# A two-layer masked attention kernel: the first and the last unit reworked, the residual of layer 0 added by DVE from PSUM

### Which function is being tuned?

```python
h = relu(layernorm(x))
q, k, v = heads(h @ w_qkv0)
o = softmax(where(adj == 0, -inf, q @ k.T / sqrt(32))) @ v
o = o @ w_proj + b_proj
x = x + o + (layernorm(o) * gamma + beta)
h = relu(layernorm(x))
q, k, v = heads(h @ Wq + bq), heads(h @ Wk + bk), heads(h @ Wv + bv)
o = softmax(q @ k.T / sqrt(32) + (1 - adj) * -1e9) @ v
out = x + (o @ Wo + bo)
```

### Which lines change?

The diff does six things. (1) The first unit: GpSimd calls multiply and power once on constants (`warm`), PE runs 18 and 14 matmuls on an identity (`keep_warm`), the four q/k projection tiles go to four different banks, ACT makes the high part of the second weights and copies the turned masks, the statistics of the second unit are taken after the mask's step, and the bias join moves into the first full step. (2) The last unit: DVE halves the exponentials of all 8 heads, PE sums and spreads the rows in one matmul against ones, DVE takes reciprocals of the spread rows (512 columns, in halves for the odd heads), and the output projection goes to four banks of its own, with one addition a tile and two stores. (3) In layer 0 the residual and beta + bias are joined on GpSimd beforehand, and DVE adds the projection from PSUM to them; GpSimd's addition of 128x1024 goes. (4) Layer 1's v copies go from ACT to DVE. (5) `LAID_BY` has one T less in layer 0, eleven as before in layer 1, 8 less in the last unit. (6) Many extras have new places.

```diff
-QK_HIGH_AT = ((3, 0), (3, 3), (4, 1), (5, 0))
-QK_LOW_AT = ((3, 0), (4, 0), (4, 2), (5, 1))
+QK_HIGH_AT = ((3, 0), (3, 3), (4, 1), (4, 3))
+QK_LOW_AT = ((3, 1), (4, 0), (4, 2), (5, 1))
-SUMS_AT = (2, 0)
+SUMS_AT = (1, 3)
+LAST_HALF_AT = ((2, 1), (2, 2), (3, 0), (3, 3), (4, 3), (5, 3), (6, 3), (7, 3))
+LAST_RECIP_AT = (6, 1)
+LAST_SPREAD_AT = (5, 2)
-FINISH_AT = ((7, 0), (7, 2))
+FINISH_AT = ((7, 1), (7, 2))
-EVEN_EVICT_AT = (7, 1)
-V_EVICT_AT = ((6, 0), (6, 1))
+EVEN_EVICT_AT = (7, 2)
+V_EVICT_AT = ((5, 2), (6, 1))
-EVEN_MAX_AT = (6, 2)
-EVEN_NEGATE_AT = (6, 2)
+EVEN_MAX_AT = (6, 3)
+EVEN_NEGATE_AT = (6, 3)
-STATS_AT = ((2, 2), (2, 2))
+STATS_AT = ((2, 1), (3, 0))
-RESULT_STATS_AT = ((0, 2), (1, 2))
-RESULT_MOMENTS_AT = (1, 3)
-V_BY_VECTOR = (0, 0)
+RESULT_STATS_AT = ((0, 3), (1, 1))
+RESULT_MOMENTS_AT = (1, 2)
+V_BY_VECTOR = (0, 1)
...
-LAID_BY = ('TSSSTSSSSTSTTSSTTSTSSSTSSTSTTTTT', 'SSSTSSSSSSTTSSTSTSTTSSSTSSTSSSTT', 'SSSTTTTTTTTTTTTTTTTTTTTTTTTTTTTT')
+LAID_BY = ('TSSSTSSSSTSTTSSTTSTSSSTSSTSTTSTT', 'TSSSTSSSSSTTSSTSTSTTSSSTSTSSSSST', 'SSTTSTTSTTSTTSTTSTTSTTSTTSTTSTTT')
...
+            pool.tensor_tensor(warm[:], eps[:], minus_one[:], ALU.mult).then_inc(warmed, 1)
+            pool.wait_ge(warmed, 1)
+            pool.tensor_tensor(warm[:], eps[:], minus_half[:], ALU.pow).then_inc(warmed, 1)
...
-                    if s == 2 and t.has(-2) and t.layer(-2) == 0:
-                        bias_residual(t, -2)
-                        need(pool, proj_done, t.count(2, -1))
-                        need(pool, res_biased, t.count(2, -1))
-                        both = x_res[t.parity(-2)]
-                        pool.tensor_tensor(both[:], both[:], proj[:], ALU.add).then_inc(res_added, 1)
...
-                    if s == 3 and t.has(-1) and t.layer(-1):
+                    if s == 4 and t.has(-1) and t.c <= LAST:
                         bias_residual(t, -1)
...
+                        if t.c == -2 and (s, q) == CENTRE_AT[0]:
+                            act.wait_ge(w_loaded[1], 16)
+                            nc.scalar.activation(w_hi[1][:], w_in[1], ACT.Copy, scale=W_SCALE).then_inc(w_high, 1)
+                            copy_masks()
...
+                    need(dve, res_biased, t.count(2, -1, k + 1))
+                    res = x_res[t.parity(-1)][:, tiles, :]
+                    nc.vector.tensor_tensor(res, bank, res, ALU.add).then_inc(res_added, 1)
+
                     need(dve, result_done, t.count(1, -1))
                     nc.vector.tensor_tensor(proj[:, tiles, :], bank, twice(bias_o[0]), ALU.add).then_inc(proj_done, 1)
...
+            def halve_last(h):
+
+
+                need(dve, prob_done, 32 * LAST + 4 * h + 4)
+                need(dve, denom_ready, LAST)
+                nc.vector.tensor_tensor(last_half[h // 4][:, h % 4, :, :], prob[:, h, 0:2, :], prob[:, h, 2:4, :], ALU.add
+                                        ).then_inc(last_half_done, 1)
+
+            def reciprocals_last(g, columns):
+
+                need(dve, sums_spread[g], 1)
+                need(dve, heads_done, 2 * LAST - 1 + g)
+                nc.vector.reciprocal(recip[g][:, columns], score_q[g][:, columns]).then_inc(last_recip[g], 1)
...
+            def finish_last():
+
+                normalise_last_even()
+                for n in range(2):
+                    columns = slice(n * DIM, (n + 1) * DIM)
+                    reciprocals_last(1, columns)
+                    normalise_last_odd(n, columns)
+                for n in range(TILES):
+                    add_last(n)
...
+            def keep_warm(count):
+
+                wide = ident_b[:, :].unsqueeze(1).to_broadcast([PARTS, TILES, PARTS])
+                for _ in range(count):
+                    nc.tensor.matmul(work[0][:].rearrange("p (t n) -> p t n", t=TILES), ident_b[:], wide, start=True, stop=True)
...
+            def spread_sums(g):
+
+                need(pe, last_half_done, 4 * g + 4)
+
+                need(pe, max_done, 32 * UNITS)
+                for i in range(2):
+                    for j in range(4):
+                        last = nc.tensor.matmul(score_q[g][HEAD * j:HEAD * (j + 1), :], ones_f[:, 0:HEAD],
+                                                last_half[g][:, j, i, :], start=(i == 0), stop=(i == 1))
+                last.then_inc(sums_spread[g], 1)
+
+            def project_last(half):
+
+                for n in range(TILES):
...
+            def finish_last(t):
+
+                times_v(t, -1, 1, 0)
+                spread_sums(1)
+                times_v(t, -1, 1, 1)
+                project_last(0)
+                project_last(1)
```

More of the change, by code:

```diff
@@ L34 @@
 UNITS = 2 * BATCH
+LAST = UNITS - 1
 TILES = TOKENS // PARTS
@@ L119, in by_vector @@
 def by_vector(t, h):
-    return t.c == UNITS - 1 and h >= 4
+    return t.c == LAST or (t.c == LAST - 1 and h == HEADS - 1)
 def pattern(t):
-    return LAID_BY[2 if t.c == UNITS - 1 else t.layer(0)]
+    return LAID_BY[2 if t.c == LAST else t.layer(0)]
 def laid_by(t, n):
@@ L221, in low, with qk_bank @@
             return qk_parts[:, 2 * (m // 2) + 1, m % 2, :]
+        def qk_bank(t, m):
+            return (score_k + [pv])[m] if t.c == -2 else work[m % 2]
         def heads_of(t, d, g):
@@ L261, in build @@
         work = [ps(f"work{n}") for n in range(2)]
+        last_out = (work[1], work[0], score_k[0], score_k[1])
         adj_loaded, consts_loaded = sem("adj_loaded"), sem("consts_loaded")
@@ L375, in turn_sums, with load_residual @@
                     sp.dma_start(recip[g][:, :], rows).then_inc(recip_spread[g], 16)
[L377 to L383, removed]
+            def load_residual(t, d):
+                n = t.parity(d)
+                need(sp, stored[n], 16 * (t.unit(d) // 2))
+                b = t.unit(d) - BATCH * t.layer(d)
+                src = x1 if t.layer(d) else x
                 sp.dma_start(x_res[n][:], tokens(src, b)).then_inc(res_loaded[n], 16)
@@ L408, in step @@
                     place_max(t, 0, 1)
-                if t.has(-1) and t.layer(-1):
-                    load_residual(t)
-                if t.has(-1):
+                if t.has(-1) and t.c <= LAST:
+                    load_residual(t, -1)
+                if t.has(-1) and t.c <= LAST:
                     turn_sums(t)
+                if t.c == LAST:
+                    load_residual(t, 0)
                 if t.has(2):
@@ L427, in step @@
                     store_result(t, -2)
-                if t.has(-1) and t.layer(-1) == 0:
-                    load_residual(t)
-                if t.has(-1) and t.layer(-1):
+                if t.has(-1) and t.layer(-1) and t.c <= LAST:
                     store_result(t, -1)
@@ L449, in _ @@
             run_steps(step)
-            for n in range(2):
-                sp.wait_ge(stored[n], 16 * (UNITS // 2))
+            n, dst = LAST % 2, tokens(out, BATCH - 1)
+            for k in range(2):
+                tiles = slice(2 * k, 2 * k + 2)
+                sp.wait_ge(tile_added, 2 * k + 2)
+                sp.dma_start(dst[:, tiles, :], x_res[n][:, tiles, :]).then_inc(stored[n], 16)
+            sp.wait_ge(stored[1 - n], 16 * (UNITS // 2))
+            sp.wait_ge(stored[n], 16 * (UNITS // 2 + 1))
         @block.gpsimd
         def _(pool):
-            for n, m in enumerate((ident_f, ident_b, ident_h)):
+            for n, m in enumerate((ident_f, ident_b)):
                 pool.memset(m[:], 0.0).then_inc(zeroed, 1)
@@ L502, in bias_residual @@
                     tiles = x_res[n][:, 2 * k:2 * k + 2, :]
-                    add = twice(bias_o[1] if t.layer(d) else beta_b)
+                    add = twice(bias_o[1] if t.layer(d) else bias_res)
                     pool.tensor_tensor(tiles, tiles, add, ALU.add).then_inc(res_biased, 1)
@@ L609, in step @@
                                 need(act, pv_done, t.count(4, -1, 2 * (s // 4 + 1)))
-                                need(act, half_done, t.count(8, -1, s + 1))
+                                if t.c == LAST and s == HEADS - 1:
+                                    need(act, late_half_done, 1)
+                                else:
+                                    need(act, half_done, t.count(8, -1, s + 1))
                             nc.scalar.activation(prob[:, s, q, :], score_k[(4 * s + q) % K_BANKS][:], ACT.Exp,
@@ L718, in finish_0 @@
                 need(dve, scaled_done, t.count(2, -2, k + 1))
+                need(dve, res_added, t.count(2, -2, k + 1))
                 tiles = slice(2 * k, 2 * k + 2)
@@ L781, in work_of, with sum_late @@
                     take_projection(t, 0)
-            def sum_last(t, h):
+            def sum_late(h):
                 half = x_in[:].rearrange("p t d -> p (t d)").rearrange("p (t n) -> p t n", t=2)
[L786 to L794, removed]
+                need(dve, prob_done, 32 * (LAST - 1) + 4 * h + 4)
+                nc.vector.tensor_tensor(half, prob[:, h, 0:2, :], prob[:, h, 2:4, :], ALU.add).then_inc(late_half_done, 1)
```

(87 more changed lines are left out.)

127 lines of the change are left out of this document (95 added, 32 removed).

### Where does the old version spend its time?

The page is one execution under the profiler, slowest core; times in us unless marked ns, Lnnn a source line. Parts: engine busy times, 40 slices in busy tenths (PEclk is TensorE's granted clock), DMA queues, the critical chain, the costliest instruction groups (busy, mean ns, idle before and its releaser), DMA issues.

```text
span 1385.0 us, 25072 instructions
## 1 busy us (share of the span) xinstructions
PE 1303.2 (94%) x7497; PEld 578.0 (42%) x7497; DVE 1126.1 (81%) x3027; ACT 1154.9 (83%) x2127; POOL 1154.2 (83%) x795
## 2 busy tenths in 40 slices
PE   4899999999999999999999999999999999999983
PEld 2334444444444444444444444444444444444322
DVE  4877889889889889889888988788888888777741
ACT  2398988889888888888899899999999999998840
POOL 4088799999999999999999998888988888888770
PEclk9899999999999999999999999999999999999997
DMA  5322233442333442332343333344333333432111
GB/s 171 87 63 67 67 90 89 108 108 64 89 95 85 103 108 71 89 95 81 100 107 80 94 109 86 97 108 108 83 77 97 100 89 98 108 92 73 38 47 62
DMA packets 103751, 124.06 MB, mean 90 GB/s; under 512 B 19648, under 2 KB 69824, under 8 KB 103616
## 3 DMA queue, kind: packets, MB, share of 16 engines
q1 hardware_dynamic: 103616, 122.46, 33.2%
HBM read 54.00 MB, written 17.30 MB: 51 GB/s over the span
## 4 chain that ended last, share of the span: by engine, by line
PE 78%; DVE 8%; ACT 5%; issue 4%; DMA 3%; POOL 2%; SPq 0%; DVEq 0%; ACTq 0%; POOLq 0%
PE pv L873 16%; PE score_k L849 14%; PE score_q L859 14%; PE work L908 11%; PE work L920 6%; PE score_k L848 5%; PE work L886 4%; PE work L936 4%; DVE unused L667 3%; DVE x_res L721 2%; ACT prob L611 2%; PE work L893 2%; DMA recip<-recip_rows 2%; ACT centred L578 1%; PE work L928 1%
## 5 line engine op out<-in xcount | busy, mean ns | idle before, releaser
L667 DVE CUSTOM_DVE_ANT_0 unused<-score_q,mask_q 128x512 bf16<-128x512 f32 x1024 | 682.6, 685 | 175.8 <-PE score_q L859 172.8
L611 ACT ACTIVATE prob<-score_k 128x512 f32<-128x512 f32 x1024 | 587.6, 591 | 123.6 <-PE score_k L849 120.3
L484 POOL TENSOR_TENSOR half_sum<-prob 128x1024 f32<-128x1024 f32 x252 | 603.4, 2394 | 53.6 <-ACT prob L611 31.0
L488 POOL TENSOR_TENSOR prob_sum<-half_sum 128x512 f32<-128x512 f32 x252 | 336.5, 1335 | 89.1 <-PE work L886 71.7
L849 PE MATMUL score_k<-stack 97*128 97x512 f16 x1024 | 391.0, 382 | 10.6 <-ACT score_k L587 7.1
L859 PE MATMUL score_q<-stack 96*128 96x512 f16 x1024 | 391.4, 383 | 9.4 <-DVE row_max L667 5.7
L587 ACT ACTIVATE score_k<-mask_k 128x512 f32<-128x512 bf16 x590 | 352.3, 601 | 17.7
L873 PE MATMUL pv<-prob,v 128*32 128x512 f32 x2048 | 247.7, 602 | 2.8 <-DVE x_res L699 2.8
L849 PEld LDWEIGHTS score_k<-stack 97*128 97x128 f16 x1024 | 99.6, 97 | 172.4 <-issue 82.8
L848 PE MATMUL score_k<-mask_k,ident_b 128*128 128x512 bf16 x434 | 165.5, 381 | 1.8 <-ACT prob L611 1.7
L859 PEld LDWEIGHTS score_q<-stack 96*128 96x128 f16 x1024 | 100.7, 98 | 131.4 <-DVE row_max L667 43.6
(11 more groups left out here) (84 smaller groups left out, 1453.8 us busy)
## 6 DMA issues: line engine op xcount, KB each, us to landing
stack<-qk_parts SPq DMA_DIRECT2D x384, 128.0 KB, 2.4
x_in<-x SPq DMA_DIRECT2D x32, 512.0 KB, 6.9
recip<-recip_rows SPq DMA_DIRECT2D x64, 256.0 KB
x_res<-x SPq DMA_DIRECT2D x32, 512.0 KB, 5.4
x<-x_res SPq DMA_DIRECT2D x16, 512.0 KB, 3.3
out<-x_res SPq DMA_DIRECT2D x16, 512.0 KB, 3.2
prob<-w_qkv SPq DMA_DIRECT2D x2, 768.0 KB, 7.8
prob<-adj SPq DMA_DIRECT2D x1, 1024.0 KB, 8.3
```

Source lines behind the costliest of these rows:

```text
L484: pool.tensor_tensor(half_sum[:], prob[:, h, 0:2, :], prob[:, h, 2:4, :], ALU.add).then_inc(half_done, 1)
L488: pool.tensor_tensor(prob_sum[:, h, :], half_sum[:, 0, :], half_sum[:, 1, :], ALU.add).then_inc(sum_done, 1)
L611: nc.scalar.activation(prob[:, s, q, :], score_k[(4 * s + q) % K_BANKS][:], ACT.Exp, scale=1.0 / (ROOT * S_SCALE)).then_inc(prob_done, 1)
L667: nc.vector.tensor_tensor_reduce(out=unused[:, q % 2, :], in0=score_q[q % 2][:], in1=mask_q[:, q, :], scale=1.0, scalar=-3.0e38, op0=ALU.a ...
```

### What were the times without the change?

| | before |
|---|---|
| time, median of 3 runs | 1384.97 us (1384.77 to 1385.15) |
| profiled execution: its own time, its span | 1386.8 us, 1385.0 us |
| PE busy | 1303.2 us (94%) |
| DVE busy | 1126.1 us (81%) |
| ACT busy | 1154.9 us (83%) |
| GpSimd (POOL) busy | 1154.2 us (83%) |
| PE busy from 0 to 60 us, from 1345 to 1385 us | 36.4 us, 19.2 us |

### What happened to the run time?

Run time went up by 1.5%.

| | before | after |
|---|---|---|
| time, median of 4 | 1385.06 us (1384.77 to 1387.72) | 1406.85 us (1405.15 to 1408.92) |
| ratio | | 1.0154, 95% interval 1.0132 to 1.0175 |
| span of the profiled execution | 1385.0 us | 1403.4 us |
| PE busy | 1303.2 us | 1326.4 us |
| DVE busy | 1126.1 us | 1187.0 us |

What follows compares the result with a forecast made beforehand. TensorE was taken to set the pace in the middle (busy 94%), chains of waits the ends. First unit -9.5, last unit -18.5 and -3, middle -3.5, +5 and -1 sum to -30.5 us: 1354 us, range 1344 to 1366.

Steps and rivals of the forecast that it cites:

- the sum for the middle: Units between the two ends: mask matmul minus 3.5 us, DVE's residual addition plus 5, v copies minus 1.
- one mask matmul less: Layer 0: PE loses one mask matmul of 0.22 us a unit, minus 3.5 us in all.
- DVE's residual addition ahead of the copy PE waits for: Layer 0: DVE adds the residual before the copy that frees PE's bank, plus 5 us.
- layer 1's v copies on DVE: Layer 1: v copies on DVE relieve ACT, minus 1 us.
- The rival that was named: Layer 0: DVE's additions delay PE 22 us, the tail gives back 10, ending at 1387 us; chance of slower 0.02.
- The last unit: Kernel's end: 15 us after the last exponential, minus 18.5, and minus 3 for PE's waits inside the last step.
- The reciprocal of 256 columns: Last unit: DVE's reciprocal costs about 2.4 us, twice on the chain.
- The first unit: Kernel's start: power, projection, mask copies and weight rounding, and maxima together give about minus 9.5 us.
- an early dummy call of GpSimd's power: First unit: a dummy call hides about 2.5 us of the first power's 3.16 us.
- the projection: First unit: dummy matmuls and banks without eviction waits bring 24 matmuls from 8.29 to about 5.3 us, minus 3.
- the clock in the first maxima: First unit: the maxima start without the half clock of 30 to 40 us, minus 1.5 us.

Runs made afterwards that it cites:

- the early places back: The changed kernel with the seven tables of the early slots (projections' evictions, sums, statistics, turned high half) as before; 1363.56 us.
- the late places back: The changed kernel with the six tables of the last slots (last additions, even maxima, scaling, evictions of pv and v) as before; 1378.51 us.

### Why was the prediction wrong?

**The measured outcome has one main cause.** The steps of layer 0 grew by 3.2 us, and 2.8 us of that came with the new places of the small extras, which moved DVE's instructions with two SBUF inputs at the end of a step under GpSimd's wide additions: the last five of a step took 9.15 us, against 7.05 before and 6.99 with the places put back. With the thirteen tables of places put back and all else as changed, the kernel took 1356.2 us instead of 1406.9 (0.9769 of the kernel before, 0.9749 to 0.9789). With GpSimd's pairwise sums of layer 0 cut to 64 of 512 columns (those denominators are then not the reference's), and the new places kept, it took 1356.3 us and those five 3.43 us; in the changed kernel no other engine waited for GpSimd in units 4 to 13, so the trace shows no other way in which the lighter GpSimd could have helped.

**How it works.** In units 3 to 29 there are 114 such DVE instructions. Over 0.8 us took 93 of them in the changed kernel, 68 in the kernel before and 80 with the old places in the changed one; each of these met a wide GpSimd operation at its start and ended about 0.55 us behind that operation. The number alone does not set the time: with seven of the thirteen tables put back 96 took over 0.8 us and the kernel 1363.6 us, since the five at the end of a step took 7.05 us there. The Trainium skill, in the page "SBUF — State Buffer", section "Who interferes with whom", states that a DVE instruction with two SBUF inputs contends with a GpSimd instruction that reads SBUF, through a shared pair of ports that one of them holds for its whole instruction. By that rule, DVE waits out GpSimd's instruction and the loss depends on the moment of meeting; the traces agree for the wide additions, with 0.68 us alone and up to 2.6 us caught. They do not for GpSimd's instructions on 4 columns, which read SBUF as well: the 33 DVE instructions that began beside one in the kernel before took at most 0.69 us. The end of a layer-0 step holds five such instructions between DVE's row maxima, and PE waits behind DVE there: for the copy that frees its bank (1.9 us a step in the changed kernel, 0.8 before) and for the maxima (1.2 us a step, 0.04 before). PE's idle time explains 2.1 of the 3.2 us; stretches at half clock (below) another 0.5, and the rest was not traced.

**The step that failed** was the sum for the middle. It had three terms: one mask matmul less (-3.5 us), DVE's residual addition ahead of the copy PE waits for (+5 us), layer 1's v copies on DVE (-1 us). The new places were listed in the change, and it put them at nothing without a reason. Layer 0 with the change of layer measured +45.6 us. The term that it did price was priced at the wrong cause: DVE's addition put alone into the kernel before gave 1386.3 us (0.9991, 0.9978 to 1.0004), and taking the additions out of the changed kernel, so that the residual of layer 0 lacks the projection, gave 1405.7 us. It costs next to nothing either way (about 0.4 us a step in the changed kernel, which the clock took back), although DVE's busy time goes up by 1.8 us a step in the kernel before. The rival that was named, 22 us from these additions, had the right side and the wrong mechanism. (Its sum also seems to count the 5 us of the forecast twice: 1354 - 5 + 22 + 10 gives 1381 us, not 1387.) The warning stood in the trace of before: products by gamma that took 1.65 us on average where the same shape from PSUM took 0.69.

**The mask matmul** was forecast at -3.5 us. With the old mask pattern of layer 0 the changed kernel took 1409.0 us instead of 1406.9 (the ranges of the runs overlap), and its steps were 44.44 instead of 44.42 us: it was worth next to nothing while PE waited for DVE.

**The last unit** was sized well. From the last exponential to the end it took 12.5 us (forecast 15, before 33.6), the last unit's own step 4.2 us less (forecast 3). The reciprocal of 256 columns was forecast at 2.4 us and took 1.75.

**The first unit** was forecast at -9.5 us and gave -2.2. The first term that failed is 2.5 us from an early dummy call of GpSimd's power, whose 3.16 us were read as the cost of a first call. In the changed kernel the early dummy power took 1.02 us, and the real one still 3.24. Its timeline shows another reason:

```profile
6.77 0.96 DVE L678 TENSOR_SCALAR w_hi<-prob 128x1536 f16<-128x1536 f32 x1
6.86 0.93 POOL L501 TENSOR_TENSOR var_eps<-moments,eps 128x4 f32<-128x4 f32 x1 [3.44 <-DVE moments L702]
7.76 1.76 DVE L687 SCALAR_TENSOR_TENSOR w_lo<-prob,w_hi 128x1536 f16<-128x1536 f32 x1
7.87 3.24 POOL L504 TENSOR_TENSOR rstd<-var_eps,minus_half 128x4 f32<-128x4 f32 x1
9.84 1.23 DVE L925 TENSOR_SCALAR mask_q<-prob 128x2048 bf16<-128x2048 f32 x1 [0.32 <-DMA prob<-adj]
```

The power ends at 11.11 us, 0.04 us after DVE's mask conversion, and the addition ahead of it 0.06 us after DVE's `w_hi`; in the kernel before the same two ends lie 0.03 and 0.05 us apart. Here GpSimd is the one that seems held. That reading rests on the traces alone.

The second is the projection, forecast at 3 us less. Its 24 matmuls took 7.3 us (16.56 to 23.83 us), 1.0 less than before. TensorE's granted clock in the changed kernel (start:end, length, busy times, PEclk third from the end):

```profile
13.70:20.50 6.80, 5.90 (x18) 3.02 (x19) 1.94 (x3) 1.85 (x4) 6.68 (x2) 0.50 0.32 95
20.50:34.20 13.70, 9.67 (x57) 4.91 (x55) 7.38 (x22) 7.66 (x11) 3.92 (x6) 1.00 0.42 93
34.20:44.40 10.20, 8.08 (x19) 2.71 (x20) 8.60 (x27) 0.60 (x1) 0.00 (x0) 0.50 0.35 84
```

The 18 dummy matmuls ended at 8.49 us and PE then idled 5.3 us up to its first real work; the projection began at the half level, 1.2 GHz, with its matmuls 0.43 us apart until 20 us (until 23 us before). The first score matmul came 3.9 us sooner (30.3 against 34.2 us). The third is the clock in the first maxima, forecast at 1.5 us less: they did not escape the half level, which returned from 34.2 to 44.4 us (before it lasted from 30.3 to 47.4).

The lead of 3.9 us shrank before the clock fell. The change takes the second unit's statistics after the mask's step, and PE now waits for them right after its first score matmul:

```profile
27.15 1.56 POOL L501 TENSOR_TENSOR var_eps<-moments,eps 128x4 f32<-128x4 f32 x1 [6.38 <-issue]
32.52 0.66 PE L1005 MATMUL work<-ident_f,centred 128*128 128x128 f32 x4 [1.82 <-ACT centred L610]
```

The second score matmul came at 33.0 us against 35.5, so 1.4 us of the lead were gone. The GpSimd addition in the first line took 1.56 us where the same one takes 0.20 in the kernel before; it ended 0.06 us after DVE's second `w_lo`, and so again seems held. At 44.6 us the lead was 2.8 us, so the half level took nothing more from it, and where the last 0.7 us went was not followed.

**With the places of before** the rest of the change takes 1356.2 us, and the forecast was 1354. By its trace the first unit gave -2.0 us (forecast -9.5), layer 0 and the change of layer +3.2, units 18 to 30 -6.2 (together -3.0, forecast +0.5 for the middle in all), the last unit -4.0 and the end -21.1 (forecast -21.5 together). The total agrees because terms that missed cancel: the first unit gave 7.5 us too little, the middle and the end 7 us too much. And that agreement does not save the prediction, since the places decided the sign.

### What carries over to other kernels?

A place in an engine's program is a price of its own: when DVE runs instructions with two SBUF inputs beside long GpSimd additions that read SBUF, check in the timeline which of them meet before and after, and above all those that PE waits behind, since moving small operations by a slot or less can cost more than adding one. Compare an instruction's mean with the same shape from PSUM; a mean of 1.65 us against 0.69 says that it is being caught. Where it is caught decides: 1.3 us more in the middle of a step cost nothing here, 2.1 us more at its end went with 2.7 us of step at full clock. Busy time that grows on an engine says little: here +1.8 us a step cost nothing at one set of places, and moves that added no work cost 2.8 us a step.

### What did the runs show of the hardware?

- A DVE product or addition of 128x512 fp32 with two SBUF inputs takes 0.68 us beside a GpSimd power on 4 columns, and up to 2.6 us beside additions of 128x1024 (2.9 with the early places back).
- It also goes the other way. A GpSimd addition of 128x1024 that began 0.13 us after such a DVE instruction took 2.77 us instead of 2.35. With one table of places put back in the changed kernel, that of DVE's first last addition, 16 DVE instructions that began 0.07 us after such an addition still took 0.68 us, and the addition 2.97.
- DVE's reciprocal from PSUM took 1.75 us for 256 columns and 3.35 us for 512, about 6.2 ns for each further column; 32 columns from SBUF took 0.35 us.
- In the changed kernel, where PE waited 3.1 us a step, four stretches of 3.4 us at the half level fell into units 1 to 15, and none in the kernel before, where it waited 0.95 us. Steps with one took about 45.4 us and steps without 43.9, so these cost about 6 of the 45.6 us of layer 0. Waiting alone doesn't settle it: with the late places put back PE waited 2.8 us a step and no such stretch came, and with GpSimd's addition back it waited 1.7 us a step and five came. One such step (start:end, length, busy times, PEclk third from the end):

```profile
534.19:579.59 45.40, 42.31 (x235) 18.06 (x234) 39.96 (x103) 36.76 (x70) 36.06 (x27) 0.96 0.31 83
```
